# Setup work as a stream beside chunk 0, and own merge entries for the last feed-forward

**Profile.** How to read it: one execution, slowest core, us unless ns; L and a number is a source line. 1 busy time by engine, 2 the same in 40 slices (tenths; PEclk the granted TensorE clock), 3 DMA queues, 4 the chain that set the end, 5 groups by cost and what they waited for, 6 DMA issues and landing times.

```text
span 3336.8 us, 45399 instructions
## 1 busy us (share of the span) xinstructions
PE 2895.6 (87%) x14848; PEld 2382.9 (71%) x14848; DVE 2755.6 (83%) x4627; ACT 2087.7 (63%) x3843; POOL 1909.6 (57%) x1533
## 2 busy tenths in 40 slices
PE   5457689898999989899989989899998989898898
PEld 3345478777777868777777868777786877777676
DVE  5295989899898979889897979989797989989441
ACT  0455567675767767576766767576776767575433
POOL 0484757476675747566675647567575747666110
PEclk7658699999999999999999999999999999999998
DMA  7112023131323223221323223131323323133131
GB/s 239 42 39 84 32 92 105 70 118 46 124 85 113 94 93 112 79 95 63 117 99 111 92 79 117 61 122 67 118 92 102 105 81 112 47 108 124 42 133 44
DMA packets 152770, 308.57 MB, mean 92 GB/s; under 512 B 18364, under 2 KB 96980, under 8 KB 135124
## 3 DMA queue, kind: packets, MB, share of 16 engines
q1 hardware_dynamic: 151992, 302.53, 26.7%
q0 software_dynamic: 272, 1.57, 0.1%
q10 hardware_dynamic: 272, 1.57, 0.1%
HBM read 288.27 MB, written 17.36 MB: 92 GB/s over the span
## 4 chain that ended last, share of the span: by engine, by line
PE 44%; DVE 22%; issue 14%; ACT 10%; POOL 6%; DVEq 0%; DMA 0%; POOLq 0%; ACTq 0%; SPq 0%
PE ps_B L1696 10%; PE ps_B L1801 8%; DVE hs L1475 8%; DVE acc L1439 8%; PE ps_A L1696 8%; PE ps_H L1691 7%; PE ps_H L1709 3%; POOL bu L1078 3%; PE ps_B L1691 3%; POOL z L1119 3%; PE ps_B L1845 2%; PE ps_B L1709 2%; ACT ps_A L1259 2%; DVE hA L1667 1%; ACT hid L1311 1%
## 5 line engine op out<-in xcount | busy, mean ns | idle before, releaser
L1078 POOL TENSOR_TENSOR bu<-z,bb 128x512 f32<-128x512 f32 x1024 | 1294.8, 1287 | 241.1 <-DVE hs L1475 134.7
L1475 DVE TENSOR_TENSOR_SCAN hs<-ps_A,state,bu 128x512 f32<-128x512 f32 x768 | 976.0, 1276 | 21.4 <-ACT ps_A L1259 13.5
L1259 ACT ACTIVATE ps_A<-dt,a_neg 128x512 f32<-128x512 f32 x1024 | 699.4, 686 | 419.3 <-DVE hs L1475 416.7
L1691 PE MATMUL ps_H<-ident,hs 128*128 128x128 f32 x4096 | 653.7, 294 | 220.5 <-DVE acc L1439 128.8
L1691 PEld LDWEIGHTS ps_H<-ident,hs 128*128 128x128 f32 x4096 | 528.4, 151 | 350.2 <-DVE acc L1439 156.3
L1439 DVE SCALAR_TENSOR_TENSOR acc<-ps_H,ctok,acc 128x512 f32<-128x512 f32 x960 | 702.0, 733 | 32.2 <-PE ps_H L1691 29.1
L1801 PE MATMUL ps_B<-ws_out,hid 128*128 128x256 f32 x2944 | 697.3, 381 | 10.6 <-ACT hid L1311 4.9
L1801 PEld LDWEIGHTS ps_B<-ws_out,hid 128*128 128x128 f32 x2944 | 538.2, 191 | 80.4 <-ACT hid L1403 9.4
L1696 PE MATMUL ps_B<-fh,ws_in 128*128 128x512 f32 x1440 | 542.1, 419 | 4.4 <-ACT rows_x L1276 4.0
L1475 DVE TENSOR_TENSOR_SCAN hs<-ps_A,bu 128x512 f32<-128x512 f32 x256 | 312.1, 1221 | 26.9 <-ACT ps_A L1259 20.7
L1696 PEld LDWEIGHTS ps_B<-fh,ws_in 128*128 128x128 f32 x1440 | 271.3, 188 | 60.0 <-ACT rows_x L1276 7.8
(11 more groups left out here) (344 smaller groups left out, 4805.2 us busy)
## 6 DMA issues: line engine op xcount, KB each, us to landing
ws_in<-w_split SPq DMA_DIRECT2D x126, 1024.0 KB, 4.9
bb<-b_rows SPq DMA_DIRECT2D x256, 256.0 KB, 3.7
ws_out<-in_L_ffn_V_rwkv SPq DMA_DIRECT2D x64, 512.0 KB, 5.2
ws_out<-in_L_ffn_W SPq DMA_DIRECT2D x32, 512.0 KB, 11.5
w_split<-ws_in SPq DMA_DIRECT2D x8, 1024.0 KB, 5.0
xb<-in_L_attn_x SPq DMA_DIRECT2D x16, 512.0 KB, 6.1
n<-in_L_attn_x SPq DMA_DIRECT2D x16, 512.0 KB, 3.8
out<-xb SPq DMA_DIRECT2D x16, 512.0 KB, 2.8
```

The source lines that it names most:

```text
L1078: pool.tensor_tensor(bu[:, u % 4, :], z[:, d, :], bb[:, s % 2, :], ALU.mult)\
L1259: act.activation(b.t[:, :], dt[:, d, :], ACT.Exp, scale=a_neg[:, d, s:s + 1])\
L1475: dve.tensor_tensor_scan(hs[:, s % 2, d, :], b.t[:, :], bu[:, k % 4, :], state[:, s, d:d + 1] if i % CPB else 0.0, ALU.mult, ALU.add)\
L1691: return pe.transpose(dst, src, ident[:, :])
```

**Timings so far.**

| what | before |
| --- | --- |
| median of three executions | 3337.84 us |
| the profiled execution | 3338.62 us, span 3336.8 us |
| TensorE (PE) busy | 2895.6 us, 87% |
| VectorE (DVE) busy | 2755.6 us, 83% |
| ScalarE (ACT) busy | 2087.7 us, 63% |
| GpSimd (POOL) busy | 1909.6 us, 57% |
| busy in 2600 to 2800 us, amid the steady chunks | PE 183.26, DVE 181.13, ACT 138.35, POOL 126.24 of 200 us |

**Reference program.**

```python
for layer in (0, 1):
    mod = silu(c) @ wmod                      # 6 rows of 256 for each of 4 batches
    sa, ca, ga, sb, cb, gb = mod              # ga, gb clipped away from zero
    h = layernorm(x) * (1 + ca) + sa
    x = x + ga * mixer(h)
    h = layernorm(x) * (1 + cb) + sb
    x = x + gb * ffn(h)
# layer 0 mixer: selective scan, with xn = layernorm(h) * norm_w + norm_b
z = xn @ W_in; gate = silu(xn @ W_gate); dt = clip(softplus(z @ W_dt + b_dt), 0.001, 1)
state = exp(dt * A) * state + dt * B * z      # 16 states for each of 512 channels, over time
y = sum(state * C) * gate; out = h + y @ W_out
# layer 0 ffn: one expert
y = (gelu(h @ W1 + b1) @ W2 + b2) * softmax(h @ Wr.T)[expert]
# layer 1 mixer: linear recurrence with one decay for each of 16 heads, then @ Wo and layernorm
# layer 1 ffn: attention-like gate with Wr, Wv, Wo, then layernorm and
# two squared-ReLU experts and one sigmoid-gated one with (Ws @ W2), of which the bids pick one
```

**Change tried.** Layer 0's modulation rows and the folded weights of chunk 0 stay in the first block; chunk 0's x is loaded there. The product of Ws and W2, the eight splits, layer 1's modulation rows and the sums for Wq and Wv become a fourth stream w, merged into chunk 0 on each engine. The high parts move from VectorE to ScalarE, the residuals from VectorE to GpSimd. Buffers are laid over others so that both can live at once. The feed-forward of chunk 15 gets entries with the prefix `end_` in PACE, and the numbers in the rest of the table are new; a few of them are shown.

```diff
-             lane(x_stream, pace, range(NCH - 1)), lane(x_stream, pace, [NCH - 1], "last_")]
+def weave(pace, step, n_stream, f_stream, x_stream, w_stream):
+    lanes = [lane(w_stream, pace, [0], "w_"), lane(n_stream, pace, range(NCH)), lane(f_stream, pace, range(NCH - 1)),
+             lane(f_stream, pace, [NCH - 1], "end_"), lane(x_stream, pace, range(NCH - 1)),
+             lane(x_stream, pace, [NCH - 1], "last_")]
     due = [next(pieces, None) for pieces in lanes]
     at = 0
     while at < NCH * N_S or any(d is not None for d in due):
...
-        "x": -352, "mod_s": -43, "x_twice": -11, "bc": -2, "b": 10, "mod_f": 108, "ffn_0": 108, "ffn_1": 117,
...
+        "w_fold": 3, "w_in0": 15, "w_in1": 26, "w_out0": 36, "w_in2": 38, "w_out1": 48, "w_in3": 49, "w_out2":
+        49, "w_in4": 55, "w_out3": 66, "w_in5": 72, "w_out4": 72, "w_in6": 73, "w_out5": 83, "w_in7": 84,
+        "w_out6": 87, "w_out7": 92, "w_mods": 92, "x": -356, "mod_s": -59, "x_twice": 3, "bc": 6, "b": 8,
...
+        "w_low0": 35, "w_low1": 43, "w_low2": 53, "w_low3": 58, "w_low4": 69, "w_low5": 88, "w_low6": 89,
+        "w_low7": 95, "mean0": -40, "rstd0": -35, "h0": -25, "mean1": -16, "rstd1": -13, "gx": 18, "u0": 25,
...
+        "w_w_s_t": 25, "w_high0": 32, "w_high1": 40, "w_high2": 47, "w_high3": 51, "w_high4": 64, "w_high5": 83,
+        "w_high6": 86, "w_high7": 90, "sum0": -55, "sq0": -37, "norm0": -32, "sum1": -21, "sq1": -17, "norm1":
...
+        "w_rows": -27, "w_sums": 8, "w_columns": 90, "xnl0": 1, "xnl1": 3, "clip0": 20, "clip1": 20, "clip2":
...
+        "w_turn": -103, "w_rows": -98, "w_prod": 27, "w_columns": 39, "xn0": 4, "xn1": 6, "bc": 11, "dt0": 12,
...
+                sp.dma_start(xb[0][:, :, :], x_v[0:1].rearrange("a p t m -> p (a t) m")).then_inc(s_xin.sem, 16)
                 for dst, src in small:
                     sp.dma_start(dst, src).then_inc(u_load, 16)
                 for k, name in enumerate(["L1_attn_Wq", "L1_attn_Wv"]):
-                    sp.dma_start((wq_st, wv_st)[k], kp(w[name])).then_inc(u_load, 16)
+                    sp.dma_start((wq_st, wv_st)[k][:, :, :], kp(w[name])).then_inc(u_load, 16)
                 sp.wait_ge(u_zero, 1)
                 for dst, src in padded:
                     sp.dma_start(dst, src).then_inc(u_load, 16)
-                for n in range(2, len(pieces)):
-                    if n == 2:
-                        sp.wait_ge(u_bias, 1)
-                    if n == 3:
-                        sp.wait_ge(u_bias, 3)
-                    sp.wait_ge(u_split, n - 1)
-                    for at, m, src in pieces[n]:
-                        sp.dma_start(staged(n)[:, :, at:at + m], src).then_inc(u_stage[n % 2], 16)
-                    if n >= 3:
-                        store_split(sp, n - 1)
-                store_split(sp, len(pieces) - 1)
-                for k in range(2):
-                    sp.wait_ge(u_store[k], 16 * NSLOT // 2)
-                sp.wait_ge(u_rows, 2)
-                sp.dma_start(mods[:, :], modrow[:, :]).then_inc(u_mods, 16)
+                sp.wait_ge(u_rows, 1)
+                sp.dma_start(mods[:, 0:LAYER_ROWS[0] * C], modrow[0][:, 0:LAYER_ROWS[0] * C]).then_inc(u_mods, 16)
                 sp.wait_ge(u_mods, 16)
...
-                split(0)
-                rows_of(0)
+                split_w_in()
+                rows_of(dve, 0)
                 split_w_dt()
-                for n in range(2, SW):
-                    split(n)
-                dve.wait_ge(u_prod, 4)
-                dve.wait_ge(u_split, SW - 1)
-                step(dve.tensor_copy(staged(SW)[:, :, 0:C], psum["H1"][:, :].rearrange("p (m c) -> p m c", m=KC)))
-                split(SW)
                 dve.wait_ge(u_load, n_small)
-                rows_of(1)
-                for n in range(SW + 1, len(pieces)):
-                    split(n)
...
+                def w_stream(_):
+                    yield "fold"
+                    for dst, src in ((w_s, w["L1_ffn_Ws"]), (w_2, w["L1_ffn_W2"])):
+                        sp.dma_start(dst[:, :, :], kp(src)).then_inc(u_fold, 16)
+                    for n in range(NSLOT + 1):
+                        if n < NSLOT:
+                            yield f"in{n}"
+                            if n == 0:
+                                sp.wait_ge(u_mm, 6)
+                            if n >= 2:
+                                sp.wait_ge(v_low, n - 1)
+                            for at, m, src in slots[n]:
+                                sp.dma_start(wst[n % 2][:, :, at:at + m], src).then_inc(v_stage[n % 2], 16)
+                        if n:
+                            yield f"out{n - 1}"
+                            sp.wait_ge(v_low, n)
+                            sp.dma_start(w_split[n - 1], wsp[(n - 1) % 2][:, :, :, :].bitcast(F32)
+                                         .rearrange("p h k m -> p (h k m)")).then_inc(v_store[(n - 1) % 2], 16)
+                    yield "mods"
+                    sp.wait_ge(u_rows, 2)
+                    sp.dma_start(mods[:, LAYER_ROWS[0] * C:], modrow[1][:, 0:LAYER_ROWS[1] * C]).then_inc(u_mods, 16)
+                weave(PACE["sp"], step, n_stream, f_stream, x_stream, w_stream)
...
+                def w_stream(_):
+                    for n in range(NSLOT):
+                        yield f"low{n}"
+                        pool.wait_ge(v_high, n + 1)
+                        pool.tensor_tensor(wsp[n % 2][:, 1], wst[n % 2][:, :, :], wsp[n % 2][:, 0].bitcast(F32),
+                                           ALU.subtract).then_inc(v_low, 1)
+                weave(PACE["pool"], step, n_stream, f_stream, x_stream, w_stream)
...
+                def w_stream(_):
+                    yield "w_s_t"
+                    act.wait_ge(u_turn, 2)
+                    act.activation(w_s_t[:, :, :], psum["B3"][:, :].rearrange("p (d c) -> p d c", d=2), ACT.Copy)\
+                       .then_inc(u_turned, 1)
+                    for n in range(NSLOT):
+                        yield f"high{n}"
+                        act.wait_ge(v_stage[n % 2], slot_staged(n))
+                        if n >= 2:
+                            act.wait_ge(v_store[n % 2], 16 * (n // 2))
+                        if n == SW:
+                            act.wait_ge(u_prod, 4)
+                            act.wait_ge(v_low, n - 1)
+                            act.activation(wst[n % 2][:, :, 0:C], psum["B3"][:, :].rearrange("p (m c) -> p m c", m=KC),
+                                           ACT.Copy).then_inc(v_sw, 1)
+                            act.wait_ge(v_sw, 1)
+                        act.activation(wsp[n % 2][:, 0], wst[n % 2][:, :, :], ACT.Copy).then_inc(v_high, 1)
+                weave(PACE["act"], step, n_stream, f_stream, x_stream, w_stream)
...
+                def w_stream(_):
+                    step = step_of(dve)
+                    yield "rows"
+                    rows_of(dve, 1)
+                    yield "sums"
+                    for k, wt in enumerate((wq_st, wv_st)):
+                        for c in range(KC):
+                            step(dve.tensor_reduce(w_kq[:, c, C + k * NH:C + (k + 1) * NH],
+                                                   wt[:, c, :].rearrange("p (h d) -> p h d", h=NH), AX, ALU.add))
+                    for wt in (w_fo, w_3):
+                        step(dve.tensor_scalar(wt[:, :, :], wt[:, :, :], 0.5, None, ALU.mult))
+                    yield "columns"
+                    keep_columns(dve, 1, psum["B1"])
+                    dve.memset(carrier[:, :], 0.0).then_inc(v_late, 1)
+                weave(PACE["dve"], step, n_stream, f_stream, x_stream, w_stream)
...
+                def w_stream(_):
+                    yield "turn"
+                    pe.wait_ge(u_fold, 16 * (len(folded) + 2))
+                    for k in range(KC):
+                        for c in range(KC):
+                            last = turn(psum["B3"][:, k * C + c * P:k * C + (c + 1) * P], w_s[:, c, k * P:(k + 1) * P])
+                    last.then_inc(u_turn, 1)
+                    yield "rows"
+                    mod_rows(pe, 1)
+                    yield "prod"
+                    pe.wait_ge(u_turned, 3)
+                    for m in range(KC):
+                        for k in range(KC):
+                            last = pe.matmul(psum["B3"][:, m * C:(m + 1) * C], w_s_t[:, k, m * P:(m + 1) * P],
+                                             w_2[:, k, :], start=k == 0, stop=k == KC - 1)
+                    last.then_inc(u_prod, 1)
+                    yield "columns"
+                    pe.wait_ge(u_rows, 2)
+                    mod_columns(pe, 1, psum["B1"])
+                weave(PACE["pe"], step, n_stream, f_stream, x_stream, w_stream)
```

More of the change, by code:

```diff
@@ L32 @@
 N_NAR = 2 * E_MOE + P
-ROWS = ["cA0", "sA0", "gA0", "gB0", "gB0b", "cA1", "sA1o", "gA1w", "gA1b", "cB1", "sB1", "gB1", "cB0", "sB0", "sA1"]
+ROWS = ["cA0", "sA0", "gA0", "gB0", "gB0b", "cA1", "sA1o", "gA1w", "gA1b", "cB1", "sB1", "gB1"]
```

(261 more changed lines are left out.)

26 lines of the change are left out of this document (7 added, 19 removed), and 114 rows, old and new, of the table PACE.

**Outcome.** Change in run time: -1.5%.

The changed kernel takes 3286.65 us (median of four executions, 3285.99 to 3289.71), the kernel before 3337.15 us in the same comparison: 50.5 us less, a ratio of 0.985 (95% interval 0.9836 to 0.9865). The forecast was 3294 us, with 3278 to 3308 us. The profiled execution is the slowest of the four, 3289.71 us, with a span of 3287.9 us, so the two traces differ by 48.9 us.

The account below looks back on a forecast made before the run. Serial preparation was taken to bound the kernel ahead of chunk 0, VectorE chunk 0's scan. From 3337.8 us, minus 42 (setup), plus 4 (given back), minus 6 (end), steady chunks zero: 3294 us, range 3278 to 3308 us (8 in 10).

Parts of the forecast that it names:

- The setup ahead of chunk 0: Before chunk 0: lifting splits and layer 1's rows out starts ScalarE near 48 us instead of 89.70 us, 42 us gained.
- hand-over of 2.65 us: Between the first block's end and the issue of x's load, 83.06 to 85.71 us before; assumed to remain after the change.
- What chunk 0 gives back: In chunk 0, 4 us lost again to the moved work, for GpSimd's residuals and waits in the in-order DMA queue.
- The first of the two reasons: In chunk 0: eight residuals of about 2.34 us give GpSimd 19 us more, nearly filling its gaps over some 110 us.
- the row of 20 us: Profile row in chunk 0's scan: VectorE busy 20.00 of 20 us, GpSimd 17.75, ScalarE 8.00.
- The steady chunks: Chunks with VectorE and TensorE busy 181.13 and 183.26 of 200 us: only merge order shifts, zero, give or take 8 us.
- The end: Last feed-forward goes ahead of chunk 14's two normalizations on VectorE, filling part of 15 us: 6 us gained.
- The slower case: Steady chunks: new order costs each of 15 chunks 3.3 us by later release, 50 us, giving 3344 us; slower had 2%.

**Why the prediction was right, and where its reasons were not.**

**The setup ahead of chunk 0, forecast -42 us.** Right, and the main cause of the result. Weight splits and layer 1's modulation kept the first work on x waiting until 89.70 us; now it starts at 44.91 us, and the first unit of the scan at 98.1 us in place of 142.6 us, 44.5 us earlier. With the moved setup alone, and the merge table of before everywhere else, the kernel took 3297.65 us in place of 3337.38 us: 39.7 of the 50.5 us. In its trace the span was 41.3 us shorter; 34.7 us of that were gained up to the end of chunk 1's scan, and 6.7 us came from a higher clock behind the last scan, not from the setup. The term was 2.5 us too small because I kept a hand-over of 2.65 us between the blocks. That was not a price of the blocks but the landing of the modulation rows' store, issued at 81.84 us just ahead of the end; issued at 34.10 us it costs nothing, and 0.50 us remain.

**What chunk 0 gives back, forecast +4 us, for residuals that fill GpSimd's gaps and for waits in the DMA queue.** The size was near for the scan of chunk 0, 110.8 to 115.7 us. The first of the two reasons failed. Eight residuals of 2.36 us did go to GpSimd, busy for 108.98 us of 116 us. By the row of 20 us that the forecast used, GpSimd had 2.25 us free, 12 us in 110, so 19 us more should have overfilled its gaps and not nearly filled them; over the whole scan it had 17.5 us free (93.96 us busy in 111.5). Either reading made GpSimd the limit, yet with the same residuals and one store moved by four steps in the DMA queue the scan took 111.2 us (one execution). So the queue caused 4.5 of the 4.9 us: a store that waits for a residual held back the load that the scan waited for. VectorE's waits for its inputs say the same, 3.3 us before, 7.4 us in the changed kernel and 3.3 us with the store moved. The likely reason is that GpSimd makes an input in 1.28 us while VectorE needs a scan and an accumulation for it, about 1.8 us, and that four buffers between them let GpSimd catch up a residual of 2.36 us. VectorE's instructions in this scan did not get longer beside the residuals: the median was 1235 ns before and 1221 ns after for a scan without a state, and 752 and 732 ns for an accumulation. The Trainium skill, on the page "SBUF — State Buffer", section "SBUF: two separate sides", states that GpSimd and VectorE shut each other out only where VectorE reads two inputs from SBUF or runs in a two-port mode; the scan and the accumulation each have one of their two tensor inputs in PSUM, and the trace's durations, none of them longer, agree with that rule. What the forecast left out is the stretch from there to the end of chunk 1's scan, which grew from 173.6 to 177.1 us; with the store moved it was 174.7 us, and with the residuals all but left out 178.4 us, so GpSimd's work on them is not its cause, and the cause stays open.

**The steady chunks, forecast zero, give or take 8 us.** The size fell inside, the centre did not: the new numbers of the merge table took 6.1 us off chunks 2 to 15, 0.4 us for each chunk, and 8.2 us in the kernel before with the new table alone, while with the moved setup alone the stretch took 2655.4 us, the same as before. The three other kernels with the new table took 2645.8 to 2646.7 us, some 9 us less, just beyond the 8 us that were allowed. VectorE and TensorE were busy for over 90% of the time, and such small gaps can't be read from averages over a chunk.

**The end, forecast -6 us.** Right in kind, and in size partly by luck. The forecast was that the last feed-forward, with its own entries, goes ahead of chunk 14's normalizations on VectorE. It does, and TensorE's wait for its input fell from 11.96 to 4.48 us. The end behind the last scan went from 254.4 to 247.7 us, but TensorE also spent 40 us of it at half clock in place of 46 us. In the kernel before with the new table alone it again spent 46 us at half clock, and the end took 250.2 us. So the order is worth about 4 us, and the other 2.5 us or so are the clock, which the forecast had no term for.

**The slower case,** 3.3 us lost in each of the steady chunks, did not occur; every term but what chunks 0 and 1 gave back was a gain. The sum came out 7 us too high. In the profiled spans the first term was 2.5 us short, the steady chunks brought 6.1 us and the end, clock included, 0.7 us more, and chunks 0 and 1 gave back 8.4 us and not 4, which leaves 4.9 us; the remaining two lie between the profiled executions and the medians (48.9 us between the spans, 50.5 us between the medians, and a median of before 0.7 us lower than the one the forecast began from).

**What to carry to other kernels.**

Ask of each piece of setup which chunk first reads it, and end the first block with what chunk 0 reads; a store that only has to land belongs as early in that block as its data allow. When work is laid into a busy stage, look less at the engine's sum of busy time than at the in-order queues: a transfer that waits for background work must not stand ahead of one that the critical path waits for. Compare ends of kernels only beside the granted clock of the same whole stretch, not of its longest drop alone.

**What the hardware showed that I had not expected.**

The same wait of TensorE near the end, 6.46 us for the last chunk's normalization 165 to 175 us behind the last scan, was followed by 24 us at half clock (1.2 GHz) in some kernels and by 10 us in others, with the same order of work there. With the smaller drops added, TensorE was at half clock for 46 or 29 us of the end in the old order and for 40 or 23 us in the new, and the end took 254.4 or 247.7 us and 247.7 or 241.2 us. That is more than the 4 us that the new order is worth. It also varies between executions of one kernel: with the residuals all but left out, the kernel took 3277.78 us at a mean granted clock of 0.942 and 3289.66 us at 0.939. The Trainium skill, on the page "TensorE: Matmul & The Clock Gate", section "What's actually happening", names these two levels, 1.2 and 2.4 GHz, as the states that one sees, and says that the same kernel runs a different number of matmuls at the lower one from run to run; the traces agree with the two levels, and these executions with the variation. The scans of chunk 0 also ran beside a TensorE at 0.50 to 0.59 of its clock before and after the change, without a row in which VectorE waited for it longer than 0.2 us.
